# Layer 1 of a fused attention and mixture-of-experts kernel: GpSimd makes three pieces of the low weight parts in steps 0, 4 and 8 instead of 1, 3 and 5

## What was changed

In layer 1 the low part of piece 3 is made in step 0 instead of 1, piece 2 in step 4 instead of 3, piece 4 in step 8 instead of 5. Within a step the place in GpSimd's list stays: after the division, before the coefficients. Step 0 has no division.

```diff
-    LOW_AT = ({0: 2, 2: 3, 4: 4}, {1: 3, 3: 2, 5: 4})[lay.n]
+    LOW_AT = ({0: 2, 2: 3, 4: 4}, {0: 3, 4: 2, 8: 4})[lay.n]
```

## What the kernel has to compute

```python
def attention(h, wq, wk, wv, wo):
    q = (h @ wq).reshape(b, s, NH, D).transpose(0, 2, 1, 3)
    k = (h @ wk).reshape(b, s, NKV, D).transpose(0, 2, 1, 3)
    v = (h @ wv).reshape(b, s, NKV, D).transpose(0, 2, 1, 3)
    k = jnp.repeat(k, GROUPS, axis=1)
    v = jnp.repeat(v, GROUPS, axis=1)
    scores = jnp.einsum('bhqd,bhkd->bhqk', q, k) / jnp.sqrt(jnp.float32(D))
    scores = jnp.where(causal, scores, jnp.finfo(scores.dtype).min)
    attn = jax.nn.softmax(scores, axis=-1)
    out = jnp.einsum('bhqk,bhkd->bhqd', attn, v)
    return out.transpose(0, 2, 1, 3).reshape(b, s, NH * D) @ wo
...
h = x + attention(rmsnorm(x, ln1_w), wq, wk, wv, wo)
out = h + moe(rmsnorm(h, ln2_w), gate_w, w1, w2, w3)
```

## Baseline

| what | value |
|---|---|
| time of the profiled execution, its span | 1250.51 us, 1248.7 us |
| PE, DVE, ACT, POOL busy over the span | 87%, 55%, 50%, 34% |
| low parts on GpSimd in layer 1 (piece 3, 2, 4), start | 645.73, 653.40, 668.19 us; 4.57, 4.56, 4.57 us each |
| low parts on GpSimd, all 6 of both layers | 4502 to 4577 ns each |
| window 644 to 662 us: PE, POOL busy | 15.00, 17.11 us of 18 |
| window 662 to 680 us: PE, POOL busy, granted clock | 16.26, 10.91 us of 18, 0.91 |
| window 680 to 740 us: PE, POOL busy, granted clock | 58.37, 23.62 us of 60, 1.00 |
| scores to scores in the steps from 672.5 us on | 4.85 us |
| six transposes of probabilities (L490) at 670.08 us | 0.82 us |

### One profiled run, no edit

One profiled execution on the slowest core, in us unless ns is written; L12 is line 12 of the kernel. 1 busy time (PEld: TensorE's weight loads), 2 busy tenths in 40 slices (PEclk: granted clock), 3 DMA queues, 4 the chain that ended last, 5 costly groups with the idle time before them and its releaser, 6 DMA issues. The chain is left out here.

```text
span 1248.7 us, 21696 instructions
## 1 busy us (share of the span) xinstructions
PE 1089.7 (87%) x6440; PEld 754.3 (60%) x6440; DVE 692.5 (55%) x2486; ACT 625.3 (50%) x1798; POOL 419.3 (34%) x610
## 2 busy tenths in 40 slices
PE   3569899898599993988968999999994999999994
PEld 2458778787265551433356777777773566666662
DVE  5899988664224546888575556564543223332223
ACT  6245545554344433877876676676763332222221
POOL 3276555544300233444136344443444000000132
PEclk9989999999699995889989999999997999999997
DMA  9990000005281218000000000000033614040014
GB/s 313 264 251 13 1 18 1 17 3 219 72 312 51 101 69 316 9 1 2 1 1 2 1 2 18 2 18 1 2 116 140 231 52 202 1 203 1 17 47 135
DMA packets 38640, 100.77 MB, mean 81 GB/s; under 512 B 3008, under 2 KB 31488, under 8 KB 35840
## 3 DMA queue, kind: packets, MB, share of 16 engines
q1 hardware_dynamic: 34784, 89.13, 21.1%
q0 software_dynamic: 3744, 10.24, 2.3%
HBM read 67.03 MB, written 32.33 MB: 80 GB/s over the span
## 5 line engine op out<-in xcount | busy, mean ns | idle before, releaser
L1265 PE MATMUL bank<-ring,e_xsT 128*128 x552 | 265.0, 603 | 0.9 <-issue 0.5
L608 ACT ACTIVATE a_p<-a_p,a_nmax 128x128 f32<-128x128 f32 (+1 forms) x384 | 170.1, 444 | 165.1 <-DVE a_nmax L976 164.7
L757 POOL TENSOR_TENSOR a_p<-a_p,a_rinv 128x256 f32<-128x256 f32 x192 | 154.7, 827 | 230.3 <-DVE a_rinv L984 229.9
L1313 ACT ACTIVATE e_up<-bank 128x256 f32<-128x256 f32 x138 | 52.9, 383 | 269.7 <-PE bank L1265 269.5
L1339 DVE TENSOR_TENSOR e_hid<-e_up,bank 128x256 f32<-128x256 f32 x138 | 58.1, 421 | 233.2 <-ACT e_up L1313 174.5
L1239 POOL DMA_INDIRECT ys<-rows,e_home x46 | 44.1, 960 | 359.1 <-DVE rows L1348 358.2
L1265 PEld LDWEIGHTS bank<-ring,e_xsT 128*128 128x128 f32 x552 | 105.7, 193 | 78.0 <-issue 71.3
L976 DVE CUSTOM_DVE_ANT_0 a_p<-bank,con 128x128 f32<-128x128 f32 (+1 forms) x384 | 115.8, 352 | 47.8 <-issue 47.4
L1284 PE MATMUL bank<-ring,e_hidT 128*128 x552 | 141.8, 380 | 0.0
L447 PE MATMUL bank<-a_yb,whi_qkv 128*128 128x256 f32 x640 | 133.7, 305 | 8.0 <-DVE a_yb L936 4.2
L447 PEld LDWEIGHTS bank<-a_yb,whi_qkv 128*128 128x128 f32 x640 | 102.1, 193 | 32.4 <-issue 23.0
(11 more groups left out here) (213 smaller groups left out, 1931.7 us busy)
## 6 DMA issues: line engine op xcount, KB each, us to landing
ring<-wm SPq DMA_DIRECT2D x6, 6144.0 KB, 17.8
xs<-g_zero SPq DMA_DIRECT2D x2, 9252.0 KB, 68.5
wraw<-wa SPq DMA_DIRECT2D x10, 1024.0 KB, 13.7
rows<-xs SPq DMA_DIRECT2D x46, 128.5 KB, 2.1
k_rep<-ctx_rep SPq DMA_DIRECT2D x4, 1024.0 KB, 5.4
keys<-k_part SPq DMA_DIRECT2D x4, 512.0 KB, 2.6
x_planes<-ys SPq DMA_DIRECT2D x8, 256.0 KB, 6.0
x_keys<-keys SPq DMA_DIRECT2D x4, 512.0 KB, 7.1
```

Source lines behind the costliest of these rows:

```text
L608: nc.scalar.activation(p, p, ACT.Exp, scale=-1.0, bias=nmax[u % 3][:, k:k + 1], accum_out=total[u % 3][:, k:k + 1]).then_inc(expd, 1)
L757: nc.gpsimd.tensor_tensor(p, p, r[:, :, k:k + 1].to_broadcast([P, 2, n]), ALU.mult).then_inc(p_ok, 1)
L1265: mm = nc.tensor.matmul(psH[s % 2][:], xsT[:, t, k, :], ring[:, bass.ds(w, 2 * CF)], start=(k == 0), stop=(k == KB - 1))
```

## On the chip

The kernel needs nearly the same time, 0.47% less.

| | kernel before | after the change |
|---|---|---|
| first measurement, median of 7 runs each | 1250.74 us | 1244.62 us (1243.98 to 1247.95) |
| ratio, 95% interval | | 0.9953 [0.9942, 0.9965] |
| measured again later, 16 and 7 runs | 1251.05 us | 1245.44 us (1244.70 to 1250.30) |
| ratio, 95% interval | | 0.9968 [0.9951, 0.9985] |

The change makes the kernel faster: by 4.4 to 7.3 us by the first interval, by 1.9 to 6.1 us by the second. The profiled execution took 1244.08 us (span 1242.3, before 1248.7).

What follows compares the result with a forecast made beforehand. TensorE bounds most of layer 1's attention, but GpSimd its start; 1.2 + 2.8 + 0.7 + 1.5 = 6.2 us saved, less some 0.6 us of new waiting, net 5.6 us: 1244.9 us, between 1243.4 and 1247.3.

Steps and rivals of the forecast that it cites:

- The place and size of the gain: Start of layer 1's attention, where GpSimd bounds: 6.2 us saved, some 0.6 us of new waiting, net 5.6 us.
- The waits removed: TensorE's 1.23 us wait for the second division, and its 2.79 and 0.73 us behind the coefficients, were to go.
- The forecast end of the coefficients: On GpSimd, no longer behind piece 2, the coefficients were to end near 656.7 us, 5.1 us earlier.
- The first division's queue: Piece 3 in GpSimd's idle time before the first division: the second no longer queues behind it, 1.2 us saved.
- The clock behind the wait: TensorE's lower granted clock after its idle time, from 664.37 us to the next scores: about 1.5 us saved.
- The new waiting: Piece 2, from about 658.3 to 662.9 us, delays unit 8's queries and the fifth division: some 0.6 us lost.
- The feared end: Piece 2 in step 4 makes TensorE idle 5 us in step 6, clock lost again: about 1253.5 us; slower 0.02.
- Piece 4, the second half of the output weights: In step 8 it delays a division by about 1.3 us inside some 2.4 us of slack, so costs nothing.
- the later steps ... give none of it back: Steps after the start of layer 1's attention, at a fixed 4.85 us, were to keep the net 5.6 us.

## Review

### Why the prediction came out right in its total, and where a step of it failed

**The main cause** is that the norm coefficients of the second batch no longer queue on GpSimd behind the low part of piece 2, the second query half. (A unit is two heads, and each step does the scores of one unit.) Counted from the scores of unit 0, they start 14.44 us behind them instead of 19.40, 4.96 us earlier, and TensorE's waits of 2.79 and 0.73 us for what follows vanish. With piece 2 moved alone, the scores of unit 7 came 5.07 us nearer to those of unit 0 and the kernel took 1247.96 us against 1250.28 (ratio 0.9985 [0.9975, 0.9994]).

**The place and size of the gain: right.** The forecast was 6.2 us saved and 0.6 us lost again, 5.6 us net in the first steps. In the traces of the changed kernel, one from each measurement, the scores of unit 6 come 6.15 us nearer to those of unit 0, and those of units 7 and 8 5.50 us nearer. The waits removed, 1.23 + 2.79 + 0.73 = 4.75 us, were read right. The forecast end of the coefficients, 5.1 us earlier, was off by 0.1 us.

**The first division's queue: right in kind, too large.** Piece 3, the first half of the output weights, was to free 1.2 us by using GpSimd's idle time ahead of the first division. It did end 2.87 us before that division, and the 1.23 us wait went. But moved alone it brought the scores of unit 8 only 0.45 us nearer, with no gain in time (ratio 1.001 [1.000, 1.002]): TensorE waited 3.29 instead of 2.79 us for the rows, and lost 0.5 us more to the clock. With piece 2 moved as well it brought 0.46 us (34.44 instead of 34.90 us to unit 8), as TensorE, being earlier, then meets waits of 0.18, 0.25 and 0.42 us that the trace with piece 2 alone does not have.

**The clock behind the wait: seen, and sized a little high.** The prediction put 1.5 us on the low clock after the 2.79 us wait. With that wait filled with 20 matmuls, the clock stayed full and 1.20 us were saved by the scores of unit 6, 0.48 us by those of unit 8. The clock is the small part of the gain, the waits the large one.

**The new waiting: right in size.** 0.6 us was forecast for piece 2 in its new place, as it holds up the division behind it. The trace has 0.42 us for that division, and 0.65 us of the gain are lost again between the scores of unit 6 and of unit 7. Waits of 0.20 and 0.26 us for ScalarE and VectorE ahead of it were not forecast. The feared end, 5 us of idle time there and a second loss of clock, did not come: the clock stayed at 1.00 from 662 to 680 us.

**Piece 4, the second half of the output weights: right for step 8, its worth missed.** In step 8 it costs nothing, and moved alone it changes nothing (35.58 against 35.56 us from the scores of unit 1 to unit 8). But with the other two moved and piece 4 left in step 5, TensorE waited 1.02 us for the division of unit 5 and the scores of unit 8 came 1.21 us later. The prediction listed this move as free and did not say that the other two need it. So by the scores of unit 8, with the moves added one to the other, piece 2 is worth 3.83 us, piece 3 0.46 and piece 4 1.21, together 5.50.

**The failed step: "the later steps ... give none of it back".** They gave 1.5 us back. At the next batch turn, where TensorE goes over to the output rows of a finished batch, it waits 2.2 us in both kernels (2.21 us before, 2.23 after). Before the change it restarts at granted clock 1.00; after it, the clock is 0.72 and 0.71 over the six microseconds behind the restart, and the stretch between the second and third set of coefficients takes 78.36 us instead of 76.85. The moved pieces are not needed for this: the kernel before with nothing changed but its 2.79 us wait near 662 us filled shows it too (clock 0.50 over three microseconds, 78.23 us) and took 1.0009 [0.9999, 1.0018] of the time of before. In the eight traces, one of each measurement, the three that lost their clock near 662 us kept it at the turn (76.85 to 76.86 us), and the five that kept it there lost it at the turn (78.23 to 78.41 us).

That the one brings the other is not shown. The times agree for two kernels: piece 2 alone won 3.83 us by unit 8, and its time fell by 0.8 to 3.1 us, which leaves room for 3.83 less 1.42 and not for 3.83; with the wait filled, 0.48 us won and 1.38 lost fit, and 0.48 won alone does not. They speak against it for a third: piece 3 alone lost its clock near 662 us and kept it at the turn in its trace, but its median is 1.0 us above the kernel before where the steps had won 0.45. The missing 1.5 us are of the size of the loss at the turn, and nine of its ten executions have a lower mean clock than the traced one (0.938 to 0.942 against 0.945). So one kernel may lose its clock at both places in some executions and at one in others; no trace shows it, and what decides it stays open. The Trainium skill, "TensorE: Matmul & The Clock Gate", section "What's actually happening", says that the monitor's rhythm is not tied to the kernel's start, so that where a change of clock falls can vary. The turn above fits that as far as it goes, with the same 2.2 us of idle time and two outcomes, and no run here shows the rhythm itself.

**Why the total was still near: two misses cancelled, and that is luck.** 5.5 us less 1.5 leaves 4.0 us; 5.6 us was forecast. Measured were 5.9 us (4.4 to 7.3) first and 4.0 us (1.9 to 6.1) later, and the medians are 6.1 and 5.6 us apart. In the profiled executions the changed kernel is 6.4 us shorter: 5.5 us in the steps, less 1.5 at the turn, 0.6 ahead of the scores of unit 0, a stretch that differs by up to 2.8 us among the traces, and 1.9 behind the experts' first rows. That last stretch is 1.7 to 1.9 us shorter in both traces of the changed kernel (282.64 and 282.85 us against 284.50). There the low clock after a 10.2 us wait for rows lasted about 4.9 us instead of about 7.7, as the windows from that restart show, of the kernel before and of the changed one:

```profile
964.20:968.20 4.00, 3.12 (x6) 1.41 (x7) 0.00 (x0) 1.25 (x4) 4.00 (x4) 0.50 0.39 111
968.20:972.20 4.00, 4.00 (x8) 1.79 (x7) 0.42 (x1) 1.01 (x3) 0.14 (x1) 0.53 0.41 107
```

```profile
959.66:963.66 4.00, 3.49 (x7) 1.66 (x8) 0.00 (x0) 1.25 (x4) 4.00 (x4) 0.50 0.37 110
963.66:967.66 4.00, 4.00 (x14) 1.91 (x14) 0.70 (x2) 1.59 (x6) 0.17 (x1) 0.89 0.45 113
```

With piece 3 moved alone that stretch was shorter still, 282.21 us, in the fastest of its ten executions, though the kernel gained nothing in its median. So the change need not be what shortens it; whether it does stays open, and the prediction had no term for it.

### What to carry to other kernels

Work that is not urgent belongs in an in-order queue where the next item is not yet due: ahead of the first item, if the engine idles there, and never just before a short chain that starts the next batch. Check pieces that move together as a set, since one that is free alone can cost as soon as another stands close ahead of it. And where a wait is taken from TensorE, look at the next wait too: here 1.5 of 5.5 us were lost there again to the clock.

### What the runs showed of the hardware that was not expected

An idle time of 2.2 us of TensorE is followed by a low clock in five traces and not in three, and in these eight executions the clock fell there exactly where it had not fallen some 75 us earlier. Only the whole change was traced twice; its two traces agree. In two of these traces the low clock begins within the idle time (0.83 and 0.81 over its last microsecond), in three after the restart; it costs 1.4 to 1.6 us each time.

After the wait for the experts' rows TensorE's clock rose 4.5 to 7.7 us after its restart, over eight traces with much the same work ahead; the stretch to the end was 282.2 to 282.9 us in the three with 4.9 us or less, 283.7 to 284.5 us in the five others.
